# A Mamba-gated block on one core: element 0 projected alone, the others inside its scan

## The diff under test

Ahead of the scan only element 0 is projected (256 columns) and convolved as before on VectorE. Elements 1 to 3 are projected inside the scan of element 0: the four taps are multiplied into the projection weights once (`w_tap`, on GpSimd), and projection and convolution together are four matmuls over shifted columns that add up in PSUM. Their silu is made of Exp, Ln and Exp on ScalarE and one VectorE instruction for each half. The statistics of x, `skip` and c_rep of element 0 move into the scan too, and the other elements' projections to dt, B and C to later units. The loads come in another order, with ctx in one quarter and three, xs last, `direct` as four small blocks into a cleared tile. TensorE gets 34 matmuls of a tile of ones ahead of the first one, and 24 more in two places.

```diff
+BUSY_BEFORE = 34
+BUSY_BETWEEN = 24
-FIRST = (("dt_lo", 0), ("b_rep", 0), ("dt0", 0), ("dt1", 0), ("c_rep", 0), ("dt_lo", 1), ("b_rep", 1))
-PREPARE = (("dt_lo", -26), ("b_rep", -25), ("c_rep", -24), ("dt0", -22), ("dt1", -22), ("soft", -20), ("delta", -19),
-           ("high", -18), ("rest", -17), ("mid", -12), ("low", -9))
-PREPARE_1 = (("c_rep", 0), ("dt0", 0), ("dt1", 0), ("soft", 0), ("delta", 3), ("high", 4), ("rest", 5), ("mid", 7),
-             ("low", 8))
-Z_AT = (("z_exp", 6), ("z", 13))
+FIRST = (("dt_lo", 0), ("dt0", 0), ("dt1", 0), ("b_rep", 0))
+PREPARE = (("dt_lo", -20), ("b_rep", -19), ("c_rep", -18), ("dt0", -18), ("dt1", -18), ("soft", -16), ("delta", -14),
+           ("high", -13), ("rest", -12), ("mid", -10), ("low", -8))
+PREPARE_1 = (("dt_lo", 4), ("b_rep", 4), ("c_rep", 4), ("dt0", 5), ("dt1", 5), ("soft", 5), ("delta", 6), ("high", 7),
+             ("rest", 7), ("mid", 8), ("low", 9))
+INPUT = {1: ((), 1, 3), 2: ((6, 7), 8, 9), 3: ((10, 11), 12, 13)}
+Z_STATS = 1
+Z_AT = (("z_exp", 8), ("z", 13))
...
+    at[0] += [("c_rep", 0), ("in_second", 1)]
+    for q in range(NB // PAIR):
+        at[Z_STATS + q].append(("z_stats", q))
+    for b, (halves, sigmoid, activate) in INPUT.items():
+        for h, bank in enumerate(halves):
+            at[bank].append(("in", b, h))
+        at[sigmoid].append(("sigmoid", b))
+        at[activate].append(("u", b))
...
         @block.sync
-            for q in range(NB // PAIR):
-                cols = slice(q * PAIR * L, (q + 1) * PAIR * L)
-                sp.dma_start(ctx[:, cols], ctxt[:, cols]).then_inc(ld_ctx[q], 16)
+            sp.dma_start(ctx[:, 0:L], ctxt[:, 0:L]).then_inc(ld_ctx[0], 16)
             sp.dma_start(w_xp[:], xpt).then_inc(ld_xp, 16)
             sp.dma_start(w_dt[:], dtwt).then_inc(ld_xp, 16)
+            sp.wait_ge(direct_cleared, 1)
+            for j in range(NJ):
+                strip = slice(j * STRIP, (j + 1) * STRIP)
+                sp.dma_start(direct[strip, :, j, :], direct_in).then_inc(ld_direct, 16)
+            sp.dma_start(taps[:], taps_in.rearrange("t (a d) -> a t d", a=1).broadcast_to([P, DC, DI])).then_inc(
+                ld_taps, 16)
+            sp.dma_start(ctx[:, L:], ctxt[:, L:]).then_inc(ld_ctx[1], 16)
             sp.dma_start(spread[:], pick_in).then_inc(ld_sel, 16)
             sp.dma_start(gather[:], gather_in).then_inc(ld_sel, 16)
-            sp.dma_start(direct[:], direct_in).then_inc(ld_direct, 16)
             sp.dma_start(ident[:], ident_in).then_inc(ld_sel, 16)
+            sp.dma_start(xs[:], x_in.rearrange("b (h p) l -> p (b h) l", p=P)).then_inc(ld_x, 16)
...
         @block.gpsimd
+            for tap in range(DC):
+                nc.gpsimd.tensor_tensor(w_tap[:, tap, :], w_in[:], taps[:, tap, :], ALU.mult).then_inc(w_tapped, 1)
...
         @block.scalar
+            def first_u():
+                for h in range(H):
+                    act.wait_ge(conv_done, h + 1)
+                    nc.scalar.activation(u[:, 0, h, :], conv[:, h, :], ACT.Silu).then_inc(u_first, 1)
+            def exp_in(b, h):
+                if b == 1:
+                    act.wait_ge(in_second, H)
+                    act.wait_ge(cb_made, 1)
+                    ps = y_ps[:, h, :]
+                else:
+                    ps = await_slot(act, "in", b, h)
+                    if h == 0:
+                        await_u(act, b - 1)
+                nc.scalar.activation(sig[:, h, :], ps, ACT.Exp, bias=minus_cb[:, h:h + 1], scale=-1.0).then_inc(
+                    sig_exped, 1)
+            def sigmoid(b):
+                if b == 1:
+                    for h in range(H):
+                        exp_in(1, h)
+                act.wait_ge(sig_exped, H * b)
+                nc.scalar.activation(sig[:], sig[:], ACT.Ln, bias=1.0).then_inc(sig_lned, 1)
+                act.wait_ge(sig_lned, b)
+                nc.scalar.activation(sig[:], sig[:], ACT.Exp, scale=-1.0).then_inc(sig_done, 1)
...
-            activate_u(0)
-            activate_u(1)
-            run["dt_lo"](0)
-            run["b_rep"](0)
-            act.wait_ge(ld_sel, 48)
-            for h in range(H):
-                nc.scalar.activation(skip[:, h, :], ident[:], ACT.Copy, scale=v("d", h)).then_inc(skip_made, 1)
-            activate_u(2)
-            activate_u(3)
+            first_u()
             nc.scalar.preload_act_table_set("natural_log_exp_and_others")
             nc.scalar.activation(a_exp[:], v("a_log"), ACT.Exp).then_inc(a_exped, 1)
             for n, hs in enumerate(halves_of(0)):
                 run[f"dt{n}"](0)
                 soften_exp(0, n, hs)
-            for name in ("c_rep",):
-                run[name](0)
+            run["b_rep"](0)
             act.wait_ge(a_made, 1)
+            exp_delta(0)
             high(0, 0)
-            run["dt_lo"](1)
+            high(0, 1)
+            exp_delta(1)
             mid(0, 0)
-            high(0, 1)
-            exp_delta(0)
-            run["b_rep"](1)
             mid(0, 1)
...
         @block.vector
+            def activate_u(b):
+                dve.wait_ge(sig_done, b)
+                for h in range(H):
+                    if b == 1:
+                        nc.vector.scalar_tensor_tensor(out=u[:, b, h, :], in0=y_ps[:, h, :], scalar=v("conv_b", h),
+                                                       in1=sig[:, h, :], op0=ALU.add, op1=ALU.mult).then_inc(u_second, 1)
+                    else:
+                        ps = await_slot(dve, "in", b, h)
+                        nc.vector.scalar_tensor_tensor(out=u[:, b, h, :], in0=ps, scalar=v("conv_b", h),
+                                                       in1=sig[:, h, :], op0=ALU.add, op1=ALU.mult).then_inc(
+                                                           free_of("in", b, h), 1)
...
-            convolve(0)
-            convolve(1)
-            dve.wait_ge(ld_x, 16)
-            for t in range(NB * H):
-                last = nc.vector.bn_stats(stats[:, t, :], xs[:, t // H, t % H, :])
...
+            convolve_first()
+            ps = await_slot(dve, "dt_lo", 0)
+            nc.vector.tensor_copy(dt_lo[:, 0, :], ps[0:DR, :]).then_inc(free_of("dt_lo", 0), 1)
...
         @block.tensor
+            def keep_busy(count):
+                for n in range(count):
+                    nc.tensor.matmul(delta_ps[:, 0, 0:P], ones[:], ones[:], start=True, stop=True)
+            pe.wait_ge(ones_made, 1)
+            keep_busy(BUSY_BEFORE)
             pe.wait_ge(ld_w, 16)
-            for q in range(NB // PAIR):
-                pe.wait_ge(ld_ctx[q], 16)
+            pe.wait_ge(ld_ctx[0], 16)
+            for h in range(H):
+                nc.tensor.matmul(du_ps[:, h, 0:L], w_in[:, h * P:(h + 1) * P], ctx[:, 0:L], start=True,
+                                 stop=True).then_inc(in_ready, 1)
+            keep_busy(BUSY_BETWEEN)
+            def convolve(ps, b, h):
+                for lag in range(DC):
+                    ins = nc.tensor.matmul(ps[:, lag:L], w_tap[:, DC - 1 - lag, h * P:(h + 1) * P],
+                                           ctx[:, b * L:(b + 1) * L - lag], start=(lag == 0), stop=(lag == DC - 1))
+                return ins
+            def project_second(b):
+                pe.wait_ge(w_tapped, DC)
+                pe.wait_ge(ld_ctx[1], 16)
                 for h in range(H):
-                    nc.tensor.matmul(in_bank(q, h), w_in[:, h * P:(h + 1) * P],
-                                     ctx[:, q * PAIR * L:(q + 1) * PAIR * L], start=True,
-                                     stop=True).then_inc(in_ready, 1)
+                    convolve(y_ps[:, h, :], 1, h).then_inc(in_second, 1)
+            def project_in(b, h):
+                ps = open_slot(pe, "in", b, h)
+                convolve(ps, b, h).then_inc(work_ready, 1)
...
             for name, b in FIRST:
                 run[name](b)
+            keep_busy(BUSY_BETWEEN)
             for m in range(PE_AHEAD):
                 spread_unit(m)
```

More of the change, by code:

```diff
@@ L183, in flamingo_block @@
         w_in = sb("w_in", [P, DI])
+        taps = sb("taps", [P, DC, DI])
+        w_tap = sb("w_tap", [P, DC, DI])
         w_xp = sb("w_xp", [P, H, XD])
@@ L210, in flamingo_block @@
         ones = sb("ones", [P, P], BF16)
-        conv = sb("conv", [P, H, NB * L])
+        conv = sb("conv", [P, H, L])
+        minus_cb = sb("minus_cb", [P, H])
+        sig = sb("sig", [P, H, L])
         u = sb("u", [P, NB, H, L])
@@ L229, in flamingo_block @@
         state = sb("state", [P, RING, NJ * L])
-        yz = ctx[:, 0:H * L].rearrange("p (h l) -> p h l", h=H)
+        yz = sb("yz", [P, H, L])
         skip = sb("skip", [P, H, P])
@@ L255, in flamingo_block @@
         work = pb("work", [P, WORK, BANK])
-        ld_ctx = [sem(f"ld_ctx{q}") for q in range(NB // PAIR)]
+        ld_ctx = [sem(f"ld_ctx{q}") for q in range(2)]
+        ld_taps = sem("ld_taps")
         ld_w, ld_xp, ld_vec, ld_sel, ld_x = sem("ld_w"), sem("ld_xp"), sem("ld_vec"), sem("ld_sel"), sem("ld_x")
```

(125 more changed lines are left out.)

12 lines of the change are left out of this document (3 added, 9 removed).

## What the kernel has to compute

```python
x = einsum('ed,bld->bel', in_proj_w, ctx)
xc = causal_depthwise_conv(x, conv_w)              # 4 taps
u = silu(xc + conv_b[None, :, None])
x_dbl = einsum('ke,bel->bkl', x_proj_w, u)         # dt_lo (8 rows), Bm (16), Cm (16)
delta = softplus(einsum('er,brl->bel', dt_proj_w, dt_lo) + dt_proj_b[None, :, None])
def step(state, xs):                               # over the 256 tokens
    dA = exp(d_t[..., None] * -exp(A_log))
    state = state * dA + (d_t * u_t)[..., None] * B_t[:, None, :]
    return state, einsum('ben,bn->be', state, C_t)
y = (ys + D[None, :, None] * u) * silu(z)          # z = layernorm(x)
x = x + tanh(g_xattn) * y
x = x + tanh(g_ffn) * top2_mean(relu(layernorm(x) @ expert_w + expert_b))
```

## Baseline

| | before |
|---|---|
| median of 3 runs | 229.17 us |
| the profiled execution's own time | 229.94 us |
| its span in the profile | 228.0 us |
| PE / VectorE / ScalarE / GpSimd busy | 180.5 / 177.6 / 129.8 / 124.5 us |
| granted TensorE clock, mean | 0.843 |

### One profiled run, no edit

One profiled execution on the slowest core, in us unless ns is written; L12 is line 12 of the kernel. 1 busy time (PEld: TensorE's weight loads), 2 busy tenths in 40 slices (PEclk: granted clock), 3 DMA queues, 4 the chain that ended last, 5 costly groups with the idle time before them and its releaser, 6 DMA issues.

```text
span 228.0 us, 2792 instructions
## 1 busy us (share of the span) xinstructions
PE 180.5 (79%) x880; PEld 99.9 (44%) x880; DVE 177.6 (78%) x286; ACT 129.8 (57%) x288; POOL 124.5 (55%) x101
## 2 busy tenths in 40 slices
PE   1965996289726887894999886699968949989993
PEld 0333672025201134451565443266534625667782
DVE  0497769989999998999798989569893867486334
ACT  2449777179723569863477972447594524234442
POOL 0133564087934967880899899667984691010000
PEclk9975898559775579978599999679995897999999
DMA  6800147713311030500000442000000000000000
GB/s 207 282 0 0 55 129 187 299 28 92 92 46 46 0 95 0 138 0 3 3 0 1 116 120 66 23 0 0 3 24 0 0 24 3 0 0 23 26 23 23
DMA packets 17214, 12.42 MB, mean 54 GB/s; under 512 B 1736, under 2 KB 16560, under 8 KB 17072
## 3 DMA queue, kind: packets, MB, share of 16 engines
q1 hardware_dynamic: 15872, 11.14, 16.4%
q10 hardware_dynamic: 1328, 1.10, 1.5%
HBM read 8.03 MB, written 4.19 MB: 54 GB/s over the span
## 4 chain that ended last, share of the span: by engine, by line
PE 36%; DVE 21%; POOL 17%; issue 16%; ACT 6%; DMA 2%; POOLq 1%; SPq 0%; DVEq 0%; ACTq 0%
PE work L1031 13%; POOL state L517 9%; DVE state L780 8%; PE work L930 6%; DVE du_ps L771 4%; PE y_ps L990 3%; PE du_ps L946 2%; PE delta_ps L946 2%; PE work L1029 2%; PE delta_ps L922 2%; PE du_ps L949 2%; DVE sp_fix L749 2%; DMA ctx<-ctxt 2%; DVE conv L729 1%; POOL mask L481 1%
## 5 line engine op out<-in xcount | busy, mean ns | idle before, releaser
L517 POOL TENSOR_TENSOR state<-state,c_rep 128x1024 f32<-128x1024 f32 x31 | 73.8, 2381 | 41.4 <-DVE state L780 41.4
L780 DVE TENSOR_TENSOR_SCAN state<-da,du_ps 128x512 f32<-128x512 f32 x64 | 77.3, 1208 | 0.0
L1031 PE MATMUL work<-ew,xnt 128*128 128x256 f32 x256 | 70.5, 407 | 0.0
L559 ACT ACTIVATE da<-delta_ps,a_neg 128x256 f32<-128x256 f32 x128 | 52.8, 470 | 24.9 <-PE delta_ps L946 23.7
L771 DVE TENSOR_TENSOR du_ps<-du_ps,b_rep 128x512 f32<-128x512 f32 x64 | 43.7, 683 | 19.1 <-PE du_ps L946 15.6
L662 ACT ACTIVATE relus<-work,mask 128x256 f32<-128x256 f32 x64 | 30.1, 473 | 47.7 <-PE work L1031 36.0
L1031 PEld LDWEIGHTS work<-ew,xnt 128*128 128x128 f32 x256 | 47.7, 207 | 9.8 <-issue 1.0
L946 PE MATMUL du_ps<-stack,spread 96*128 96x512 bf16 x60 | 27.3, 455 | 20.5 <-DVE state L780 17.9
L946 PE MATMUL delta_ps<-stack,spread 96*128 96x512 bf16 x60 | 27.2, 454 | 0.0
L990 PE MATMUL y_ps<-state,gather 128*32 128x256 f32 x256 | 25.1, 474 | 0.0
L1029 PE MATMUL work<-eb_rows,ones 128*128 128x256 bf16 x64 | 18.6, 291 | 6.7 <-ACT relus L662 6.7
(11 more groups left out here) (98 smaller groups left out, 207.3 us busy)
## 6 DMA issues: line engine op xcount, KB each, us to landing
turn<-parts SPq DMA_DIRECT2D x9, 256.0 KB, 2.6
stack<-turn SPq DMA_DIRECT2D x18, 128.0 KB, 2.9
ew<-ew_in SPq DMA_DIRECT2D x1, 2048.0 KB, 8.4
xs<-x_in ACTq DMA_DIRECT2D x1, 1024.0 KB, 8.2
out<-x SPq DMA_DIRECT2D x8, 128.0 KB, 1.7
turn<-parts SPq DMA_DIRECT2D x6, 128.0 KB, 1.9
stack<-turn SPq DMA_DIRECT2D x12, 64.0 KB, 2.0
ctx<-ctxt SPq DMA_DIRECT2D x2, 256.0 KB, 4.9
```

The source lines that it names most:

```text
L517: nc.gpsimd.tensor_tensor(strips, strips, c_wide, ALU.mult).then_inc(scaled, 1)
L559: ins = nc.scalar.activation(da[:, m % DA_RING, cols], delta_ps[:, m % 2, cols], ACT.Exp, scale=a_neg[:, at:at + 1])
L780: nc.vector.tensor_tensor_scan(state[:, m // NU % RING, cols], da[:, m % DA_RING, :], du_ps[:, m % DU_RING, :], 0.0, ALU.mult, ALU.add).th ...
L1031: ins = nc.tensor.matmul(ps, xnt[:, b, t, k, :], ew[:, k, cols], start=False, stop=(k == 1))
```

## Timing with the edit

The kernel now needs 4.6% more time.

The changed kernel takes 239.84 us (median of 4 runs, 237.97 to 241.42) against 229.44 us: a ratio of 1.046 (95% interval 1.035 to 1.057). It is slower by about 10.4 us. The profiled execution took 241.09 us, its span is 239.3 us, the mean granted clock 0.850.

The account below looks back on a forecast made before the run. The prediction took a serial chain to bound the kernel up to the first scan, and VectorE once the scans run. 12 - 6.5 - 1 = 4.5 us gained gave 224.5 us against 229.44, range 218.5 to 231.

Parts of the forecast that it names:

- 12 us gained ahead of the first scan: Serial chain up to the first scan: u at about 8.5 us, softplus at 11, first scan at 17 instead of 29.10.
- 6.5 us of VectorE work: Between scans on VectorE: the statistics and six multiplications for u now stand there and give 6.5 us back.
- 1 us of stalls: Inside element 0's scan: 1 us lost as shifted matmuls precede the fourth spread and split values return late from memory.
- the stages behind shift by it: Stages behind element 0's scan: they only shift by the summed gain of 4.5 us.
- the 34 ahead of the first projection: Early projection matmuls: ones should move their time from 0.47 us towards 0.26 us for 256 columns.
- The other side that I named: Element 0's scan: TensorE stays slow, convolution matmuls take 23 us not 12, kernel ends at 233; slower by over 1%: 0.18.

## Afterwards

### Why the prediction was wrong

It forecast 224.5 us, and the kernel takes 239.84. Its sum had three terms: 12 us gained ahead of the first scan, 6.5 us of VectorE work and 1 us of stalls given back inside element 0, and nothing behind, where the stages would only shift.

**The main cause** of the slowdown is an entry of the task table that moves work of later elements: the sigmoid of z, from unit 8 back to unit 6 of each element, brought the kernel to 234.2 us, 5.6 of the 10.4 us. A second entry is worth about 3.5 us more: with element 3's preparation (its dt, B, C and delta) put back as well the kernel took 230.6 us, a ratio of 1.007 (1.004 to 1.011) to the kernel before. At unit 8 the sigmoid's five instructions, 3.07 us on ScalarE, stood ahead of the relu and the copy that free TensorE's output slots; a transpose waited 3.84 us (0.96 before), and the spread for the next scan waited behind it, VectorE 4.08 us for that. In a second pair of runs, both without the projections of elements 1 to 3, putting the sigmoid back shortened that wait from 4.19 to 1.23 us and the ratio from 1.034 (1.015 to 1.053) to 1.007 (1.001 to 1.013). Element 3's preparation gained nothing measurable while the sigmoid was in its way, and 1.5% once it was not: its late projections stood among the experts ahead of spreads, for which VectorE waited 4.1 us; with them put back that wait was gone. The slowdown is not the whole miss of 15.3 us: with both entries put back the kernel is still no faster than the kernel before, so none of the forecast gain is there. That part is the second and third miss below.

**The step that failed** is "the stages behind shift by it". I compared engines' busy times, and moved tasks were taken as free if their engine had room. The diff showed the sigmoid going from 6 to 8 while the transposes of the element before stayed at 8; I read that line and gave it no price. Behind unit 19 (the fourth scan of element 1, the first at which both kernels have done the same small work) the changed kernel lost 5.3 us more; with the sigmoid alone put back it lost nothing there.

**The second miss is the 1 us for stalls.** Between the first scan and unit 19 the changed kernel lost 13.4 us in its trace, and 10.9 in a second trace with the same instructions up to there, not 7.5. The moved VectorE work was sized well: it took 6.3 us where I gave 6.5, though VectorE worked only 3.0 us more in all, since other work there ran quicker (a softplus instruction of element 1 took 0.69 us in place of 2.72, one of element 2 1.09 in place of 2.57). But VectorE stood idle 10.4 us more. TensorE had room on average (in the kernel before it was busy 31.9 of 46.6 us there), but its stream is in program order: 16 instructions of shifted matmuls (3.60 us) ahead of the fourth spread made VectorE wait 2.9 us, 12 of projections of element 1 to dt, B and C (3.88 us) ahead of the eighth 2.8 us; four more waits of this kind took 0.3 to 2.2 us. The Trainium skill's page "TensorE: Matmul & The Clock Gate" says, under "Architectural detail: the array is 16× 32×32, not 1× 128×128", that TensorE's queue can pull weight loads ahead of running matmuls, and that ScalarE and VectorE take their instructions strictly in order. The trace agrees in that no matmul passed the waiting one: the transpose waited until 145.69 us, and the spread ran right after it, at 146.15, though VectorE's last scan had ended by 142.73.

**The third is the gain ahead of the first scan.** u (7.7 us; I said 8.5) and the softplus (11.5; I said 11) came as forecast; the first scan at 21.0 us, not 17: the gain was 8.1 us, not 12. From softplus to first scan took 9.6 us, no less than the 8.8 before, since that chain was not shortened: values at 14.9, spreads until 19.5, exponential, scan. I had taken almost 3 us off it without a row. The matmuls of ones ahead of the first spread did not matter: left out, the first scan came at 20.9 us. Nor did the 34 ahead of the first projection, which I expected to quicken it, settle anything: its four instructions took 1.14 us in this trace and 2.02 in the one without the input work, whose first scan came 0.8 us earlier.

**The other side that I named did not happen**: TensorE did not stay slow. The shifted matmuls took 0.23 to 0.25 us an instruction in four of their five groups and 0.47 in one.

The input work (projection, sigmoid and u of elements 1 to 3) does cost: left out along with the late sigmoid, the kernel came to 1.007 (1.001 to 1.013), against 1.022 (1.013 to 1.032) with the sigmoid alone put back, so about 3.5 us, though these intervals just touch; the traces show 3.1 us of it by unit 19. Even so 7.8 of the 8.8 us of lead were lost by unit 19: VectorE had 0.6 us more work than in the kernel before but waited 7.8 us for late spreads (3.4 before), at the longest 4.0 us behind the projections of element 1 to dt, B and C.

What stays open: why the same late sigmoid costs only about 1.7 us (ratio 1.007, 1.002 to 1.012) when put into the kernel before. The trace shows 4.1 us of it won back between units 42 and 48, where that kernel waits for masks in any case, but no run takes that wait away. Also open is how the shares add: the two parts put back and the input work left out each reach 1.007 from 1.022, and no run does both. Nor was the preparation of element 2, which the change moved too, put back by itself.

### What to carry to other kernels

Where engines run fixed streams, read a moved task by what stands next to it in each engine's stream, not by that engine's idle share: ask which instruction of another engine is released by the one queued behind it. When a change brings a start forward, check every table entry that was shifted along with it; here one constant, on work that the change was not about, cost half of the loss. Work taken out of an idle head and put between scans has to be cut into pieces that fit the lead that the feeding engine has (two spreads here); no run tried smaller pieces, so whether this would save the time is not shown.

### What the runs showed of the hardware

One wait of TensorE cost more than its length. By windows of the changed kernel around the 3.84 us that a transpose waited for the late sigmoid (columns: stretch, length, busy us with instructions of TensorE, its weight loads, VectorE, ScalarE, GpSimd; granted clock; DMA share; GB/s):

```profile
136.00:142.00 6.00, 3.92 (x25) 2.03 (x22) 6.00 (x7) 4.11 (x9) 5.66 (x7) 1.00 0.46 128
142.00:146.00 4.00, 0.30 (x2) 0.34 (x3) 0.74 (x1) 3.73 (x8) 3.88 (x3) 0.83 0.13 37
146.00:153.00 7.00, 7.00 (x28) 3.96 (x27) 3.79 (x5) 2.54 (x6) 5.62 (x5) 0.50 0.41 114
```

The granted clock was 1.00 (2.4 GHz) ahead of the wait and 0.50 (1.2 GHz) for the 7 us behind it, in all of which TensorE was busy. The added cost is not the same each time: with only element 3's preparation put back the same transpose waited 3.83 us, and the clock was 0.69, 0.50 and 0.96 in the three stretches of 2 us behind it. And 24 matmuls of ones took 1.50 us at 5.55 us, right behind real matmuls at full pace, but 2.77 us at 14.28, behind matmuls that ran at half pace (0.51 us for 256 columns): ones put just ahead of a critical matmul can run at half pace themselves, so that what they win in pace they spend in time (left out, the first scan started at 20.93 us against 21.04).
